# Edge attention: the old maxima as a fifth PSUM entry, and the fall taken by TensorE

### What does this kernel compute?

```python
q = (x @ Wq + bq).reshape(n, HEADS, D)
k = (x @ Wk + bk).reshape(n, HEADS, D)
v = (x @ Wv + bv).reshape(n, HEADS, D)
logits = jnp.einsum('ehd,ehd->eh', q[dst], k[src]) / jnp.sqrt(jnp.float32(D))
seg_max = jax.ops.segment_max(logits, dst, num_segments=n)
expv = jnp.exp(logits - seg_max[dst])
denom = jax.ops.segment_sum(expv, dst, num_segments=n)
attn = expv / denom[dst]
agg = jax.ops.segment_sum(attn[:, :, None] * v[src], dst, num_segments=n)
```

### What does the change do?

VectorE takes the least of five entries in one reduction, which writes the new maxima as bf16. The fifth is the old maxima: ScalarE copies the maxima of the step before to `m_old`, plus a large number where the step begins a new window (`fresh`), and a matmul with the identity puts them beside the four tiles' entries in PSUM. The fall is the sum of two matmuls, new maxima by the identity and old ones by its negative, in PSUM, and ScalarE's exponential reads it there. The store by window and its copy go, and so do VectorE's minimum and subtraction. The signs of the placed maxima are turned, so that a minimum serves all five. At the start of the walk `fresh` is made, and ScalarE waits for it.

```diff
-                pool.memset(last_row[:, :, P - 1:P], BIG).then_inc(ok["made"], 1)
+                pool.memset(last_row[:, :, P - 1:P], -BIG).then_inc(ok["made"], 1)
...
-                pool.memset(k.negbig[:, :], -BIG / P).then_inc(ok["made"], 1)
+                pool.memset(k.far[:, :], BIG / P).then_inc(ok["made"], 1)
...
-                        act.activation(last_row[:, :, 0:P - 1], last_row[:, :, 0:P - 1], ACT.Copy, scale=BIG).then_inc(ok["rows"], 1)
+                        act.activation(last_row[:, :, 0:P - 1], last_row[:, :, 0:P - 1], ACT.Copy, scale=-BIG).then_inc(ok["rows"], 1)
...
-        tile_max = sb("tile_max", [P, HEADS], F32)
-        m_fall = [sb(f"m_fall{i}", [P, HEADS], F32) for i in range(2)]
+        m_old = [sb(f"m_old{i}", [P, HEADS], BF16) for i in range(2)]
+        fresh = sb("fresh", [P, NS], F32)
...
-        max_ps = turned_ps[:, 2, 0:TG]
+        max_ps, tile_ps, old_ps = turned_ps[:, 2, 0:TG + HEADS], turned_ps[:, 2, 0:TG], turned_ps[:, 2, TG:TG + HEADS]
-        dl_ps, p_ps = weigh_ps[:, 0, 0:TG], weigh_ps[:, 1, 0:TG]
+        dl_ps, p_ps, fall_ps = weigh_ps[:, 0, 0:TG], weigh_ps[:, 1, 0:TG], weigh_ps[:, 2, 0:HEADS]
...
-                def tile_maxima(s):
+                def new_maxima(s):
                     v.wait_ge(ok["maxima"], s.v + 1)
-                    v.tensor_reduce(tile_max[:, :], max_ps.rearrange("p (t h) -> p h t", h=HEADS), AX.X, ALU.max).then_inc(ok["tile_max"], 1)
-
-                def node_max(s):
-                    return k.m_all[:, bass.ds(window(s), 1), :].rearrange("p a h -> p (a h)")
-
-                def raise_max(s):
-                    v.wait_ge(ok["tile_max"], s.v + 1)
-                    if there(s + (-1)):
-                        v.wait_ge(ok["m_all"], s.v)
-                    v.scalar_tensor_tensor(out=m_new[ring(s, 2)][:, :], in0=tile_max[:, :], scalar=-1.0, in1=node_max(s),
-                                           op0=ALU.mult, op1=ALU.min).then_inc(ok["m_new"], 1)
-
-                def fall(s):
-                    v.wait_ge(ok["m_new"], s.v + 1)
-                    v.tensor_tensor(m_fall[ring(s, 2)][:, :], m_new[ring(s, 2)][:, :], node_max(s), ALU.subtract).then_inc(ok["m_fall"], 1)
...
                     v.wait_ge(ok["tiles"], group(s) + G)
                     v.wait_ge(ok["q"], s.v + 1)
-                    if isinstance(s.base, int) and there(s + (-1)):
+                    if there(s + (-1)):
                         v.wait_ge(ok["lg"], s.v)
...
                 def body(s, last):
                     if there(s):
-                        tile_maxima(s)
+                        new_maxima(s)
                     if there(s + 1):
                         segment_max(s + 1)
                     if there(s + 2):
                         scan(s + 2)
-                    if there(s):
-                        raise_max(s)
                     if there(s + (-1)):
                         message(s + (-1))
                         scale_sums(s + (-1))
-                    if there(s):
-                        fall(s)
                     product(s + 4)
-                    if there(s) and not last:
-                        window(s + 1)
                     logits(s + 4)
                     if there(s) and not last:
                         group(s + 5)
 
                 v.memset(msg[1][:, 0, :, :], 0.0).then_inc(ok["zeroed"], 1)
-                v.memset(k.m_all[:, :, :], 2.0 * BIG).then_inc(ok["zeroed"], 1)
-                v.wait_ge(ok["zeroed"], 3)
-                walk(v, body, 4, enter)
-                enter()
+                v.memset(m_old[0][:, :], 2.0 * BIG).then_inc(ok["zeroed"], 1)
+                v.memset(fresh[:, STEPS:NS], 0.0)
+                v.tensor_tensor(fresh[:, 1:STEPS], k.wbase[:, 1:STEPS], k.wbase[:, 0:STEPS - 1], ALU.not_equal).then_inc(ok["zeroed"], 1)
+                v.wait_ge(ok["zeroed"], 4)
+                v.tensor_scalar(fresh[:, 1:STEPS], fresh[:, 1:STEPS], 2.0 * BIG, None, ALU.mult).then_inc(ok["zeroed"], 1)
+                walk(v, body, 4, groups.clear)
+                groups.clear()
                 message(LAST)
                 scale_sums(LAST)
 
...
-                def keep_max(s):
-                    w = window(s)
-                    act.copy(k.m_all[:, bass.ds(w, 1), :].rearrange("p a h -> p (a h)"), m_new[ring(s, 2)][:, :]).then_inc(ok["m_all"], 1)
+                def reference(s):
+                    act.wait_ge(ok["m_new"], s.v)
+                    act.activation(m_old[ring(s, 2)][:, :], m_new[ring(s + (-1), 2)][:, :], ACT.Identity, bias=fresh[:, bass.ds(s.v, 1)]).then_inc(ok["m_old"], 1)
+
+                def factor(s):
+                    act.wait_ge(ok["fall"], s.v + 1)
+                    act.activation(fac[ring(s, 2)][:, :], fall_ps, ACT.Exp, scale=SCALE).then_inc(ok["fac"], 1)
 
...
                     if there(s + (-1)):
                         wide(s + (-1))
+                    if there(s):
+                        reference(s + 1)
                     if there(s + 7):
                         one_hot(s + 7)
                     if there(s):
-                        act.wait_ge(ok["m_fall"], s.v + 1)
-                        act.activation(fac[ring(s, 2)][:, :], m_fall[ring(s, 2)][:, :], ACT.Exp, scale=SCALE).then_inc(ok["fac"], 1)
-                        keep_max(s)
+                        factor(s)
                     if there(s + 6):
                         turn_copy(s + 6)
                     offsets(s + 8)
                     if there(s) and not last:
...
                     m.then_inc(ok["dl"], 1)
 
+                def fall(s):
+                    if there(s + (-1)):
+                        pe.wait_ge(ok["fac"], s.v)
+                    pe.matmul(fall_ps, k.ident_b[:, :], m_new[ring(s, 2)][:, :], start=True, stop=False)
+                    pe.matmul(fall_ps, k.minus_b[:, :], m_old[ring(s, 2)][:, :], start=False, stop=True).then_inc(ok["fall"], 1)
+
+                def old_maxima(s):
+                    if there(s + (-1)):
+                        pe.wait_ge(ok["m_old"], s.v)
+                    pe.matmul(old_ps, k.ident_b[:, :], m_old[ring(s, 2)][:, :], start=True, stop=True).then_inc(ok["maxima"], 1)
+
                 groups = {}
 
...
                     g = group(s)
                     pe.wait_ge(ok["seg_max"], s.v + 1)
-                    pe.matmul(max_ps, k.ones_b[:, :], k.negbig[:, :], start=True, stop=False)
+                    pe.matmul(tile_ps, k.ones_b[:, :], k.far[:, :], start=True, stop=False)
                     for t in range(G):
-                        at = max_ps[:, t * HEADS:(t + 1) * HEADS]
+                        at = tile_ps[:, t * HEADS:(t + 1) * HEADS]
                         hot = oh[ring(s, OHR)][:, t, :]
                         pe.matmul(at, hot, bc(k.last_b[:, bass.ds(g + t, 1)], [P, HEADS]), start=False, stop=False)
-                        m = pe.matmul(at, hot, seg_max[ring(s, 2)][:, t, :], start=False, stop=(t == G - 1))
-                    m.then_inc(ok["maxima"], 1)
+                        pe.matmul(at, hot, seg_max[ring(s, 2)][:, t, :], start=False, stop=(t == G - 1))
 
...
                     if there(s):
                         differences(s)
+                        fall(s)
+                    if there(s + 1):
+                        old_maxima(s + 1)
                     if there(s + (-1)):
                         sums(s + (-1))
                     turn(s + 7)
                     if there(s) and not last:
                         group(s + 2)
-                pe.wait_ge(ok["zeroed"], 1)
+                pe.wait_ge(ok["zeroed"], 2)
```

More of the change, by code:

```diff
@@ L711, in attend @@
         lgT_ps, runT_ps = turned_ps[0:TG, 0, :], turned_ps[:, 1, 0:TG]
-        max_ps = turned_ps[:, 2, 0:TG]
+        max_ps, tile_ps, old_ps = turned_ps[:, 2, 0:TG + HEADS], turned_ps[:, 2, 0:TG], turned_ps[:, 2, TG:TG + HEADS]
         weigh_ps = ps("weigh_ps", [P, 4, P], F32)
-        dl_ps, p_ps = weigh_ps[:, 0, 0:TG], weigh_ps[:, 1, 0:TG]
+        dl_ps, p_ps, fall_ps = weigh_ps[:, 0, 0:TG], weigh_ps[:, 1, 0:TG], weigh_ps[:, 2, 0:HEADS]
         agg_ps = ps("agg_ps", [P, 512], F32)
         names = ("tiles", "off", "square", "oh", "turned", "ohT", "q", "prod", "lg", "running", "scans",
-                 "seg_max", "maxima", "tile_max", "m_new", "m_fall", "m_all", "fac", "dl", "p", "msg", "oh32", "agg",
+                 "seg_max", "maxima", "m_new", "m_old", "fall", "fac", "dl", "p", "msg", "oh32", "agg",
                  "scaled", "acc", "zeroed")
@@ L789, in _ @@
             def _(v):
-                groups, windows = {}, {}
+                groups = {}
                 def group(s):
@@ L795, in group @@
                     return groups[s.offset]
[L797 to L804, removed]
                 def tiles(s):
@@ L819, in scan @@
                     v.tensor_tensor_scan(running[:, :], reset[s.slot][:, :], lgT_ps, -BIG, ALU.add, ALU.max).then_inc(ok["running"], 1)
-                def tile_maxima(s):
```

(18 more changed lines are left out.)

### What does the profiler show before the change?

One profiled execution on the slowest core, in us unless ns is written; L12 is line 12 of the kernel. 1 busy time (PEld: TensorE's weight loads), 2 busy tenths in 40 slices (PEclk: granted clock), 3 DMA queues, 4 the chain that ended last, 5 costly groups with the idle time before them and its releaser, 6 DMA issues. The chain is left out here.

```text
span 3932.3 us, 106711 instructions
## 1 busy us (share of the span) xinstructions
PE 3355.5 (85%) x26264; PEld 2475.4 (63%) x26265; DVE 3287.6 (84%) x8768; ACT 2575.0 (65%) x6779; POOL 2500.4 (64%) x2631
## 2 busy tenths in 40 slices
PE   7998999999999999999999983588888888887622
PEld 3446888888788888788888863455555555555422
DVE  8787999999999999999999988676766666666448
ACT  4547888888788888788888866455555555554311
POOL 0007777777777777677777732377777777777760
PEclk9998999999999999999999995599999999999755
DMA  6648888888888888888888856211111111111148
GB/s 208 227 164 248 253 255 261 257 254 257 248 260 254 260 259 257 245 251 255 258 259 256 258 182 228 63 28 33 31 31 33 33 29 33 33 28 32 23 72 336
DMA packets 369514, 683.50 MB, mean 174 GB/s; under 512 B 70326, under 2 KB 243202, under 8 KB 368898
## 3 DMA queue, kind: packets, MB, share of 16 engines
q0 software_dynamic: 157888, 427.05, 39.5%
q1 hardware_dynamic: 178566, 217.28, 16.3%
q10 hardware_dynamic: 32444, 32.10, 2.7%
HBM read 588.41 MB, written 87.78 MB: 172 GB/s over the span
## 5 line engine op out<-in xcount | busy, mean ns | idle before, releaser
L762 POOL DMA_INDIRECT KV<-kv_d,src_i x1564 | 1478.7, 945 | 816.5 <-issue 468.5
L1425 POOL DMA_INDIRECT re_src<-src_tab_d,rsrc x1024 | 985.3, 962 | 312.3 <-issue 245.2
L1026 PE MATMUL agg_ps<-msg,oh 128*128 128x264 f32 x3512 | 890.8, 397 | 1.8 <-DVE agg_ps L844 1.8
L1026 PEld LDWEIGHTS agg_ps<-msg,oh 128*128 128x128 f32 x3512 | 633.3, 190 | 86.8 <-ACT oh L935 2.0
L979 PE MATMUL Q<-q,ohT 128*128 128x256 bf16 x5328 | 662.1, 274 | 1.6
L921 ACT ACTIVATE square<-iota_b,off 128x128 bf16<-128x128 bf16 x1784 | 569.2, 392 | 0.3
L861 DVE TENSOR_REDUCE lg<-prod 128x32 f32<-128x1024 f32 x443 | 540.4, 1220 | 15.3
L849 DVE TENSOR_TENSOR msg<-KV,weigh_ps 128x1056 f32<-128x1056 f32 x439 | 542.5, 1236 | 8.1 <-issue 6.9
L857 DVE TENSOR_TENSOR prod<-KV,Q 128x1024 f32<-128x1024 f32 x443 | 532.7, 1203 | 18.0 <-POOLq L753 9.1
L979 PEld LDWEIGHTS Q<-q,ohT 128*128 128x128 bf16 x5328 | 492.7, 98 | 62.8 <-issue 0.4
L1654 PE MATMUL ex_y_ps<-ex_w,ex_hid 128*112 128x256 f32 x1792 | 441.2, 390 | 0.0
(11 more groups left out here) (289 smaller groups left out, 5578.7 us busy)
## 6 DMA issues: line engine op xcount, KB each, us to landing
q<-q_d SPq DMA_DIRECT2D x446, 192.0 KB
y_d<-ex_y ACTq DMA_DIRECT2D x56, 448.0 KB
KV<-kv_d,src_i POOLq DMA_INDIRECT x1564
rg_ye<-y_d SPq DMA_DIRECT2D x5, 3584.0 KB, 24.4
re_src<-src_tab_d,rsrc POOLq DMA_INDIRECT x1024
nu_xs<-xs_d SPq DMA_DIRECT2D x6, 2688.0 KB, 12.1
kv_d<-pr_kv SPq DMA_DIRECT2D x49, 260.0 KB, 2.2
xs_d<-pr_xs SPq DMA_DIRECT2D x49, 256.0 KB, 2.3
```

What stands on the lines that cost most here:

```text
L762: pool.indirect_dma_start(out=KV[:, t % (KVR * G), :], out_offset=None, in_=k.kv_d, in_offset=bass.IndirectOffsetOnAxis(ap=k.src_i[:, t:t ...
L1026: m = pe.matmul(agg_ps[:, 0:HEADS * HW], oh32[ring(s, 2)][:, t, :], msg[ring(s, 2)][:, t, :, :].rearrange("p h e -> p (h e)"), start=False ...
L1425: pool.indirect_dma_start(out=gs[:, t % (RING * RG), :], out_offset=None, in_=k.src_tab_d, in_offset=bass.IndirectOffsetOnAxis(ap=k.rsrc[: ...
```

### How fast was the old version?

| | us |
|---|---|
| median of 3 runs | 3935.41 |
| profiled execution | 3934.06 |
| its span | 3932.3 |
| VectorE (DVE) busy, 1000 to 2000 us | 982.58 |
| TensorE matmul (PE) busy, 1000 to 2000 us | 978.08 |
| ScalarE (ACT) busy, 1000 to 2000 us | 816.94 |
| GpSimd (POOL) busy, 1000 to 2000 us | 731.87 |
| DMA gathers of KV, whole run (1564) | 1478.7 busy, 468.5 idle for issue |

### What was predicted before the run?

The prediction took VectorE to bound the walk, with TensorE and GpSimd close behind: 0.12 us x 439 = 53 us, less 10 for jitter and the longer start, gives 43 us saved. It forecast 3892 us, between 3870 and 3921.

### What happened to the run time?

About level: a run takes 0.21% less time than it did.

The changed kernel takes 3927.78 us (median of 17 runs, 3925.24 to 3931.46), the kernel before 3935.94 us (17 runs, 3933.78 to 3939.36): ratio 0.9979, 95% interval 0.9972 to 0.9986. That is 8.2 us less, where 43 were forecast, and outside the range of 3870 to 3921 us.

The account below looks back on a forecast made before the run.

Parts of the forecast that it names:

- VectorE's term: VectorE in the walk: two instructions fewer give back 0.13 us a step, less about 0.01; 0.12 us x 439 = 53 us.
- TensorE's three matmuls: TensorE in each step: three more small matmuls cost 0.09 us, and perhaps 0.02 to 0.04 for their waits.
- The step that failed: Walk: TensorE has 0.23 us of room a step, GpSimd about 58 us over the walk, ScalarE its wait for the sums.
- TensorE's 0.23 us of waiting a step: TensorE before turning the logits: 50.0 us of waiting in about 220 steps, taken as room for the added matmuls.
- still has its wait for the sums: ScalarE in each step: swaps one small instruction for another and keeps a wait; no size given.
- A second term: Whole walk: some 10 us taken off the gain for the jitter of three nearly level engines and the longer start.
- TensorE's array: TensorE: the experiments' rival that its matmuls, 4.43 us a step with jitter, are the limit; no chance given.
- The gathers: GpSimd in the walk, third limit: 0.945 us a gather with 0.30 us around it, room for about 58 us.
- The sign: Whole kernel: faster by over 0.2% at 0.84, within 0.2% at 0.08, slower at 0.08.

### Why was the prediction wrong?

**VectorE's term held.** The two instructions taken off VectorE, with 0.27 us of duration, were counted at 0.13 us, the distances between starts, less 0.01 for the longer reduction. An undisturbed step of the changed kernel is 4.40 us on VectorE, against 4.53 to 4.54 before. The Trainium skill's page Perfetto Trace Analysis, section Optimizing Scalar/DVE Operations, says of an instruction's data-access overhead on these engines that the profiled latency is about twice the time for which the engine is busy, as the write's acknowledgement overlaps with the next instruction. This trace agrees, with 0.13 us given back of 0.27.

**TensorE's three matmuls held.** They were counted at 0.03 us each and start 0.02 to 0.03 us apart. With their waits, the way from the logits' turn to the end of the sums grew from 4.23 to 4.33 us (medians, 1000 to 2000 us).

**The step that failed: room was counted engine by engine.** The prediction took TensorE's 0.23 us of waiting a step as room, and gave ScalarE room because it "still has its wait for the sums". Both waits belong to one ring, in which each engine waits for the other: ScalarE copies the sums and works on to its copy of the turned one-hots; TensorE's sequencer waits for that copy, loads a group's number into a register and lets the logits be turned (transposed); TensorE's list runs on to the next sums; ScalarE copies those. Its four parts, in medians between 1000 and 2000 us, worked out from the instructions' starts and ends:

```
                   sums' copy to end   to the logits'   turn to end   to the sums'   half of
                   of one-hot copy     turn             of sums       copy           the sum
before                   3.491              1.235          4.234         0.122         4.54
after                    3.555              1.056          4.329         0.122         4.53
group load moved         3.555              0.843          4.308         0.122         4.41
fall's exp. moved        3.488              1.056          4.329         0.122         4.50
fall on VectorE          3.585              1.047          4.239         0.122         4.50
weights early            3.555              1.069          4.328         0.122         4.54
```

The rows below "after" are the changed kernel with one thing altered. A round of the ring spans two steps, so half the sum is its step. The sum follows the step in every kernel, whatever sets the pace; what tells is whether the second part stands above its floor. That floor is 1.01 us to the start of the turn's matmul (0.98 to its weight load): what TensorE's sequencer needs from the one-hot copy to the logits' turn, with the load of a group's number (0.30 us and 0.15 us of register work) in between. Before, this part had slack: with 1.01 the ring stands at 8.86 us, 4.43 us a step, 0.10 us under VectorE's 4.53 and not 0.23, since the 0.23 us that TensorE waits is the slack of a whole round, of two steps. The change lengthened the ring at both ends: ScalarE's part by 0.06 us (the old maxima take 0.20 us to the next start where the stored copy took 0.09, and the fall's exponential gives 0.04 back), TensorE's by 0.10 us. That makes 4.51 us at its floor, above VectorE's 4.40, so about four fifths of the gain had no way to the end; the steps also began to scatter, 4.42 to 4.87 us from message to message (5 to 95%) where they had been 4.53 to 4.59, and their mean over the walk stayed at 4.60. How that scatter divides was not separated.

**The main cause, shown.** With nothing but the register load moved ahead of the sums on TensorE's sequencer, the changed kernel took 3907.0 us in place of 3927.8, and the walk 1989.3 us in place of 2014.7; the logits' turn came 0.12 us after VectorE's scan again. The same move in the kernel before gave 3935.8 us, ratio 0.9997. So the gain was held back by the ring from ScalarE's one-hot copy through TensorE's sequencer to the sums and back. With the fall's exponential taken out of the ring's ScalarE part the kernel took 3912.9 us, which fits: 0.07 us shorter there. With the fall subtracted on VectorE again, TensorE's part is 0.09 us shorter, and the walk took 2006.2 us although VectorE does 0.07 us a step more (the kernel 3922.6 us, where the intervals overlap).

**A second term looks too small.** With the load moved, the walk was 25.9 us shorter than in the kernel before, about half of the 53 us that VectorE offers. The undisturbed step was VectorE's 4.40 us, but the mean over the walk 4.54, 0.14 us above it; before, 4.60 stood 0.07 above 4.53. That is some 31 us over the walk, an estimate from these means, where the prediction took 10 off for jitter and the longer start. What makes the steps scatter there was not tried and stays open.

**What it was not.** TensorE's array was not full: its matmuls were the same at 3907.0 us. The late weights, on which VectorE visibly waited (17.9 us of 1000), were a consequence: with the weights made early that wait vanished and the kernel still took 3925.5 us. The gathers were not the limit: GpSimd waited for messages as long as before, 30.5 us of 1000 against 29.0.

**The sign was right by luck.** The walk's length hardly changed in the profiled executions (2015.2 and 2014.7 us). The 8 us come from later stages, most of them from the routing stage's gathers: 1289.0 to 1292.9 us in the five profiles of kernels with the new tiles, 1296.0 to 1298.8 us in the three with the old ones. Why they run faster was not tried and stays open.

### What carries over to other kernels?

Before an instruction is taken off the engine that sets the pace, follow the rings among the others: from one engine's wait through the work behind it to the next engine's wait and back to the first, divided by the number of steps that a round spans. Idle time in such a ring is one piece of slack, and not room for each engine to spend. Put register loads where the engine's queue still holds work, not between a wait and the instruction that others wait for; and when a wait that shows vanishes without a gain, look at what released the engine a step earlier.

### What did the runs show of the hardware?

A register load on TensorE's sequencer took 0.30 us, with 0.15 us of register work behind it. In the trace it is no busy time, and the wait that it causes is put down to "issue". The Trainium skill's page Advanced Engine Details and Errata, section Sequencer Loop, has control instructions executed by the sequencer itself while engine instructions go into a queue. The changed kernel's trace agrees: the one-hots' turn, queued just ahead, began with its weight loads at 1506.99 us, while the register load ran (1506.9 to 1507.2), and the logits' turn, which stands behind that load, only at 1507.58. It started 0.98 us at the least after the one-hot copy's end, and 0.74 to 0.80 us in nearly half of the steps once the load was elsewhere.

ScalarE's copy with a bias from memory (128x8, the old maxima) took 301 ns and 0.20 us to the next start, the plain copy of that shape before 180 ns and 0.09 us (medians). The exponential of 128x8 took 157 ns from PSUM and 192 ns from SBUF.
